# Output product of the last chunk's leading half: rounded parts and a transposition in place of the plain product

## The chip, the cores and the metric

The kernel runs on one core of one Trainium2 chip. The metric is the device time of one execution in microseconds (us). The kernel before takes 173.25 us, the median of 3 runs (172.97 to 173.73). All work of the change lies in the last 18 us.

## The reference

The input `u` is 8 x 256 x 128 (batch, tokens, features). A first part (projections q, k, v, two causal convolutions, an output projection, the residual and a layer norm) makes `x`. The second part, the one touched here, is

```
h = silu(x W1^T s1) * (x W2^T s2)       # 128 -> 512
h = gelu(h H1^T sh1)                    # 512 -> 512
h = gelu(h H2^T sh2)                    # 512 -> 512
out = layernorm(x + (h W3^T) s3)        # 512 -> 128
```

with ternary weights times a factor, and one scale per output feature. All arrays are float32.

## The kernel before

**Tiling.** The 2048 tokens are four chunks of 512, numbered 0 to 3, each of four tiles of 128 tokens. `tok[:, c, 0, :]` holds chunk `c` with tokens on the partitions; the hidden activations lie the other way, with features on the partitions and the 512 tokens of a chunk along the free dimension, as `KB` = 4 blocks of 128 features.

**Rounded parts.** A rounded float32 matmul (`wr`, the weights rounded, which loses nothing where they are ternary times a power of two) streams one column a cycle. So that the activations keep their precision, each block is split: `hi` (ScalarE, line 565) copies the block into a rounded tile `hidden[slot][:, 0]`, `lo` (VectorE, line 685; GpSimd for a few, line 446) subtracts that from the unrounded block into `hidden[slot][:, 1]`. A product then takes 4 blocks x 2 parts = 8 matmuls (`products`, line 879), and the wait for `lo` stands ahead of both matmuls of its block (`lows`).

**Steps.** Each engine works off a list of steps in an order written out by hand (`PE_ORDER`, `DVE_ORDER`, `ACT_ORDER`, `POOL_ORDER`); a step waits on semaphores of the others, and what stands behind a waiting step waits too. `hid L c o` is output block `o` of hidden product `L` (1 or 2) of chunk `c`, 512 columns wide; `act` applies the gelu into a ring of four tiles (line 545). `@d` names the PSUM bank. The second hidden product of the last chunk (3) is cut in two halves of 256 tokens: `hidh half ob` is 8 matmuls of 256 columns, and `acth half ob` (line 571) writes the gelu unrounded into `last`, which lies in the room of `toep`. Half 1 (tokens 256 to 511) is worked off first, half 0 afterwards, but for its first block.

**Output product, two ways.** Chunks 0 to 2 go through `down u` (8 rounded matmuls, features on the partitions), `z u` (ScalarE copies it out with the scale `s3`, line 581), `ztr u` (TensorE transposes it tile by tile, line 924) and `zres u` (VectorE adds the residual, line 708). Both halves of chunk 3 go through `downt half part` (line 916): the unrounded activations are the stationary operand and the scaled weights `w3s` the moving one, so the tokens come out on the partitions and neither `z` nor a transposition is needed; `zres` adds tile by tile (line 701). A float32 matmul appears as two in the trace. For half 1, `downt 1 0` to `downt 1 3` stand one by one between the `hidh` steps; for half 0 they stand at the end.

**Last norm.** Units of `UNITS` are (chunk, first tile, last tile): unit 2 is chunk 2, unit 4 the half 1 of chunk 3, units 3 and 5 one tile each of half 0. After `zres`, VectorE takes the statistics (`zbn`, lines 716 and 719); GpSimd raises the variance to -1/2 for units 0, 1, 2 and 4 (`zrs`, lines 406 and 408), ScalarE and VectorE do it for units 3 and 5 (`zroot` line 589, `zrec` line 724); VectorE normalises (`nrm1`, line 734) and SyncE stores the unit (line 382). The end of VectorE's list is `zres 2; zbn 2; nrm1 2; zres 4; zbn 4; nrm1 4; zres 3; zbn 3; zres 5; zbn 5; zrec 3; nrm1 3; zrec 5; nrm1 5`.

Of the kernel before, what the change touches and what calls it, by code (L numbers as in the profile page):

```python
# [5 lines left out]
F32 = mybir.dt.float32  # L6
# [3 lines left out]
ALU = mybir.AluOpType  # L10
# [12 lines left out]
CW = CT * P  # L23
# [10 lines left out]
RING = 4  # L34
# [3 lines left out]


UNITS = ((0, 0, CT), (1, 0, CT), (2, 0, CT), (3, 0, 1), (3, CT // 2, CT), (3, 1, 2))  # L40
TOLD = {3: (0, 3), 4: (1, 3), 5: (0, 7)}
HW = CW // 2
LAST = CHUNKS - 1


SLOT = {(0, 0): 0, (1, 0): 1, (2, 0): 0, (0, 1): 1, (1, 1): 0, (2, 1): 1,
        (0, 2): 0, (0, 3): 2, (1, 2): 1, (1, 3): 0, (2, 2): 2}

BEFORE = {(2, 0): (0, 0), (0, 1): (1, 0), (1, 1): (2, 0), (2, 1): (0, 1), (0, 2): (1, 1), (1, 2): (2, 1),
          (1, 3): (0, 2), (2, 2): (0, 3)}  # L50

# [12 lines left out]
    @0; hid 2 1 1 @6; hid 2 1 2 @7; hid 2 1 3 @5; x1tr 3 @2; up 2 0 @41; up 2 1 @03; down 1 @6; up 2 2 @75; up 2  # L66
    3 @14; ztr 1 @0; up 3 0 @36; up 3 1 @25; up 3 2 @71; up 3 3 @40; hid 1 2 0 @3; hid 1 2 1 @6; hid 1 2 2 @2;
    hid 1 2 3 @5; hid 1 3 0 @1; hid 1 3 1 @7; hid 1 3 2 @3; hid 1 3 3 @0; hid 2 2 0 @4; hid 2 2 1 @6; hid 2 2 2
    @2; hid 2 2 3 @5; hidh 0 0 @1; hidh 1 0 @7; down 2 @3; downt 1 0 @04; hidh 1 1 @6; ztr 2 @2; hidh 1 2 @5;
    downt 1 1; hidh 1 3 @1; downt 1 2; hidh 0 1 @7; downt 1 3; hidh 0 2 @3; hidh 0 3 @6; downt 0 0 @25;  # L70
    downt 0 1-7
"""
DVE_ORDER = """
    qkve 0-1; kk; qkve 2-3; mul 0 3; mul 0 1-2; mulx 0 2; mul 0 0; mulx 0 1; mulx 0 3; qkve 4-8; mulx 0 0; qkve
# [7 lines left out]
    qy 3 6; ys 3 6; qy 3 7; w3s; ys 3 7; zres 0; zbn 0; nrm1 0; lo 1 1 0-2; res 3; lo 1 1 3; bn 3; x1l 2; lo 2 1  # L82
    0-3; gate 0 2 0-1; x1l 3; gate 0 2 2; lo 0 2 0; gate 0 2 3; zres 1; gate 0 3 0; lo 0 2 2; zbn 1; lo 0 3 0;
    gate 0 3 1-2; nrm1 1; gate 0 3 3; lo 0 3 2; lo 1 2 0-2; lo 1 3 0; lo 1 2 3; lo 1 3 1-3; lo 2 2 0-3; zres 2;
    zbn 2; nrm1 2; zres 4; zbn 4; nrm1 4; zres 3; zbn 3; zres 5; zbn 5; zrec 3;
    nrm1 3; zrec 5; nrm1 5
"""
ACT_ORDER = """
# [6 lines left out]
    2 0; act 0 2 3; hi 0 2 1; act 0 3 0; hi 0 2 2-3; act 0 3 1; hi 0 3 0; act 0 3 2-3; act 1 2 0; hi 0 3 1-3; hi  # L95
    1 2 0; act 1 2 1-2; hi 1 2 1; act 1 2 3; hi 1 2 2; act 1 3 0; hi 1 3 0; hi 1 2 3; act 1 3 1; hi 1 3 1; act 1
    3 2; hi 1 3 2; act 1 3 3; hi 1 3 3; act 2 2 0; hi 2 2 0; act 2 2 1; hi 2 2 1; act 2 2 2; hi 2 2 2; act 2 2
    3; hi 2 2 3; acth 0 0; acth 1 0; z 2; acth 1 1-3; acth 0 1-3; zroot 3;
    zroot 5
"""  # L100
POOL_ORDER = """
# [23 lines left out]
def build(nc, a):  # L125
# [6 lines left out]
    nth = {}  # L132
# [16 lines left out]
    with ExitStack() as ctx:  # L149
# [161 lines left out]
        acts = [s[1:] for s in act_steps if s[0] == "act"]  # L311
        place = {b: n for n, b in enumerate(acts)}

        def ring_of(b):
            return ring[:, place[b] % RING, :]

        def tiles(c):
            return tok[:, c, 0, :].rearrange("p (b e) -> p b e", b=CT)
# [11 lines left out]
        def zres_no(u):  # L330

            order = [s[1] for s in dve_steps if s[0] == "zres"]
            return sum(UNITS[v][2] - UNITS[v][1] if UNITS[v][0] == LAST else 1 for v in order[:order.index(u) + 1])

        def zbn_tiles(u):
            order = [s[1] for s in dve_steps if s[0] == "zbn"]
# [124 lines left out]
        def _(act):  # L461
# [5 lines left out]
            for s in act_steps:  # L467
# [35 lines left out]
                elif s[0] == "wround":  # L503
                    i = s[1]
                    act.wait_ge(wsum_ready, nth["wsum", i])
                    nc.scalar.activation(wr[:, i * SEG:(i + 1) * SEG], w[:, i * SEG:(i + 1) * SEG], ACT.Copy)\
                        .then_inc(wr_ready, 1)
                elif s[0] == "wflag":
                    src = full(act, ("wtest",))
                    nc.scalar.activation(wflag[:, 1:], src[0:1, 0:SEGS], ACT.Copy, accum_out=wflag[:, 0:1])\  # L510
                        .then_inc(wflag_ready, 1)
                elif s[0] == "yT":
                    c = s[1]
                    src = full(act, ("ytr", c))
                    if c >= 2:
                        full(act, ("wo", c - 2))
                    nc.scalar.activation(yT[:, c % 2, :], src, ACT.Copy).then_inc(yT_ready, 1)
                elif s[0] == "nrm":
                    c = s[1]
                    act.wait_ge(mrs_ready, nth["rs", c])  # L520
                    m = rstd[:, 0, c, 2, :]
                    nc.scalar.activation(m, m, ACT.Copy, scale=-1.0).then_inc(nmrs_ready, 1)
                    act.wait_ge(nmrs_ready, nth[s])
                    for i in range(CT):
                        t = tiles(c)[:, i, :]
                        nc.scalar.activation(t, t, ACT.Identity, bias=m[:, i:i + 1], scale=rstd[:, 0, c, 1, i:i + 1])\
                            .then_inc(norm0_ready, 1)
                elif s[0] == "x1h":
                    c = s[1]
                    src = full(act, ("x1tr", c))  # L530
                    if c >= 2:
                        act.wait_ge(made["up"], 2 * upto("up", c - 2))
                    nc.scalar.activation(x1T[:, 0, c % 2, :], src, ACT.Copy).then_inc(x1h_ready, 1)
                elif s[0] == "act":
                    layer, c, ob = b = s[1:]
                    if layer == 0:
                        src, func = full(act, ("up", c, ob), 0), ACT.Silu
                    else:
                        src, func = full(act, ("hid", layer, c, ob)), ACT.Gelu
                    scale = scales[:, 0 if layer == 0 else 1 + layer, ob:ob + 1]  # L540
                    if nth[s] == 1:
                        act.wait_ge(loaded["small"], 16 * SMALL)
                    if place[b] >= RING:
                        lows(act, acts[place[b] - RING])
                    nc.scalar.activation(ring_of(b), src, func, scale=scale).then_inc(act_ready, 1)  # L545
                elif s[0] == "hi":
                    layer, c, ob = b = s[1:]
                    if layer == 0:
                        act.wait_ge(gate_ready, nth["gate", 0, c, ob])
                    else:  # L550
                        act.wait_ge(act_ready, nth[("act",) + b])
                    slot, old = SLOT[layer, c], BEFORE.get((layer, c))
                    if old is None:

                        if slot == 2:
                            act.wait_ge(made["head"], upto("head", 2))
                        elif slot == 1:
                            act.wait_ge(addx_ready, max(nth["addx", 3, r, 2] for r in (0, 1)))
                        else:
                            full(act, ("inv", 2, 1))  # L560
                    elif old[0] < 2:
                        act.wait_ge(made["hid"], max(nth["hid", old[0] + 1, old[1], o] for o in range(KB)))
                    else:
                        act.wait_ge(made["down"], max(nth["down", u] for u, x in enumerate(UNITS) if x[0] == old[1]))
                    nc.scalar.activation(hidden[slot][:, 0, ob, :], ring_of(b), ACT.Copy).then_inc(hi_ready, 1)  # L565
                elif s[0] == "acth":
                    _, half, ob = s
                    src = full(act, ("hidh", half, ob))
                    act.wait_ge(made["head"], upto("head", LAST))
                    cols = slice(half * HW, (half + 1) * HW)  # L570
                    nc.scalar.activation(last[:, ob, cols], src[:, cols], ACT.Gelu, scale=scales[:, 3, ob:ob + 1])\
                        .then_inc(last_ready, 1)
                elif s[0] == "z":
                    u = s[1]
                    _, lo, hi = UNITS[u]
                    src = full(act, ("down", u))
                    if u < 2:
                        full(act, ("inv", 3, 1))
                    else:
                        full(act, ("ztr", u - 2))  # L580
                    nc.scalar.activation(z[:, u % 2, lo * P:hi * P], src[:, lo * P:hi * P], ACT.Copy,
                                         scale=s3[:, 0:1]).then_inc(z_ready, 1)
                elif s[0] == "zroot":
                    u = s[1]
                    c, lo, hi = UNITS[u]
                    act.wait_ge(mv1_ready, zbn_tiles(u))
                    if nth[s] == 1:
                        act.wait_ge(const_ready, 6)
                    nc.scalar.activation(rstd[:, 1, c, 0, lo:hi], mv[:, 1, c, lo:hi, 1], ACT.Sqrt, bias=eps[:, 0:1])\
                        .then_inc(root_ready, 1)  # L590
# [3 lines left out]
        def _(dve):  # L594
# [3 lines left out]
            for s in dve_steps:  # L598
# [82 lines left out]
                elif s[0] == "lo":  # L681
                    b = s[1:]
                    dve.wait_ge(hi_ready, nth[("hi",) + b])
                    t = hidden[SLOT[b[:2]]]
                    v.tensor_tensor(t[:, 1, b[2], :], ring_of(b), t[:, 0, b[2], :].bitcast(F32), ALU.subtract)\  # L685
                        .then_inc(lo_ready, 1)
                elif s[0] == "w3s":
                    dve.wait_ge(made["head"], upto("head", LAST))
                    dve.wait_ge(loaded["small"], 16 * SMALL)
                    for i in range(SEGS):  # L690
                        dve.wait_ge(loaded[f"w{i}"], 16)
                    v.tensor_tensor(w3s, w[:, NW - KB * P:].rearrange("p (k e) -> p k e", k=KB),
                                    s3_row[:].unsqueeze(1).broadcast_to([P, KB, P]), ALU.mult).then_inc(w3s_ready, 1)
                elif s[0] == "zres" and UNITS[s[1]][0] == LAST:
                    u = s[1]
                    _, lo, hi = UNITS[u]
                    half, part = TOLD[u]
# [41 lines left out]
        def _(pe):  # L739
            def into(s, which=0):  # L740

                before = previous[s, which]
                if before:
# [34 lines left out]
                    elif old[0] == "hidh":  # L778
                        pe.wait_ge(last_ready, nth[("acth",) + i])
                    elif old[0] == "downt":  # L780
                        pe.wait_ge(zres_ready, zres_no((5, 4)[i[0]]))
                return psum[:, bank[s][which], :]

            def attention(s):
# [236 lines left out]
```

## Time and profile before

| | |
|---|---|
| median of 3 runs | 173.25 us |
| the profiled execution's own time | 173.3 us |
| its span, first to last instruction | 171.5 us |
| granted TensorE clock | 1.00 |
| busy: TensorE, VectorE, ScalarE, GpSimd | 164.6, 124.8, 101.2, 78.9 us |

The span leaves out 1.8 us that lie around it (173.3 less 171.5). Start times below are counted from the span's start. TensorE's matmuls overlap in the records (each lasts longer than the distance to the next), so the distance of two starts is the pace, not the duration.

### The profile page before, as it was taken

Reading aid. Unit: us, or ns where it says so; the run is one execution under the profiler, and the core shown is the slowest. Engines: PE = TensorE matmul, PEld = TensorE weight load, DVE = VectorE, ACT = ScalarE, POOL = GpSimd, SP = SyncE. Lnnn points to the kernel's source line nnn. Section 1 sums busy time; section 2 is a strip of 40 time slices with the busy share of each in tenths; the row PEclk is TensorE's granted clock in tenths of the full one; section 3 lists DMA queues with packets and bytes.
Section 4 is the critical chain, followed back from the end, with each engine's and each line's share of the span. In section 5 each row is a group of like instructions: output and inputs, shape, how many; then the busy total and the mean of one; then the engine's idle time right before and its main releaser. Section 6 shows DMA issues by size and latency. Waiting matters only on the chain.

```text
span 171.5 us, 2546 instructions
## 1 busy us (share of the span) xinstructions
PE 164.6 (96%) x792; PEld 131.9 (77%) x792; DVE 124.8 (73%) x259; ACT 101.2 (59%) x166; POOL 78.9 (46%) x88
## 2 busy tenths in 40 slices
PE   7899998999999999999999999999999999999990
PEld 2677575657988875888888888888888888889990
DVE  0349999999999997992535989674469984431573
ACT  2260699011115319655469994777999988674361
POOL 2007699999998994990200542204007640000220
PEclk9999999999999999999999999999999999999999
DMA  4999994011000000000000000010000100000022
GB/s 122 303 297 423 301 287 135 0 24 41 0 0 4 0 0 0 2 0 4 0 0 2 0 4 0 0 61 0 4 0 2 59 4 0 0 0 4 0 69 65
DMA packets 8271, 9.51 MB, mean 55 GB/s; under 512 B 896, under 2 KB 6208, under 8 KB 8256
## 3 DMA queue, kind: packets, MB, share of 16 engines
q1 hardware_dynamic: 7968, 9.06, 16.7%
q10 hardware_dynamic: 288, 0.25, 0.5%
q8 instruction: 9, 0.15, 0.5%
q14 instruction: 6, 0.05, 0.1%
HBM read 8.23 MB, written 1.07 MB: 54 GB/s over the span
## 4 chain that ended last, share of the span: by engine, by line
PE 73%; DVE 8%; POOL 6%; DMA 4%; issue 3%; ACT 3%; ACTq 1%; POOLq 0%; DVEq 0%
PE psum L879 42%; PE psum L839 13%; PE psum L838 6%; POOL xs_b L428 4%; DMA kd<-in_kd 4%; PE psum L824 3%; DVE prod_a L626 2%; PE psum L811 2%; PE psum L855 2%; DVE tok L734 1%; PE psum L804 1%; POOL rstd L408 1%; DVE stats L716 1%; DVE xs_a L626 1%; PE psum L924 1%
## 5 line engine op out<-in xcount | busy, mean ns | idle before, releaser
L879 PE MATMUL psum<-hidden,wr 128*128 128x512 f32 (+1 forms) x312 | 67.6, 372 | 0.0
L879 PEld LDWEIGHTS psum<-hidden,wr 128*128 128x128 f32 x312 | 54.2, 188 | 9.7 <-POOL hidden L446 0.2
L685 DVE TENSOR_TENSOR hidden<-ring,hidden 128x512 fp32r<-128x512 f32 x36 | 27.0, 763 | 23.3 <-ACT hidden L565 23.3
L545 ACT ACTIVATE ring<-psum,scales 128x512 f32<-128x512 f32 x44 | 29.8, 687 | 18.8 <-PE psum L879 18.4
L565 ACT ACTIVATE hidden<-ring 128x512 fp32r<-128x512 f32 x44 | 26.7, 629 | 2.7 <-DVE ring L679 2.2
L440 POOL TENSOR_TENSOR kv<-tok,k 128x512 f32<-128x512 f32 x16 | 16.7, 1069 | 19.1 <-PE psum L839 16.8
L645 DVE TENSOR_REDUCE y<-qy 128x64 f32<-128x512 f32 x32 | 20.7, 670 | 0.1
L636 DVE TENSOR_TENSOR qy<-psum,tok 128x512 f32<-128x512 f32 x32 | 20.7, 673 | 0.0
L446 POOL TENSOR_TENSOR hidden<-ring,hidden 128x512 fp32r<-128x512 f32 x8 | 11.8, 1483 | 18.7 <-ACT hidden L565 18.7
L839 PE MATMUL psum<-kv,toep 128*128 128x256 f32 x64 | 19.0, 379 | 0.0
L406 POOL TENSOR_SCALAR rstd<-mv 128x4 f32<-128x4 f32 (+1 forms) x8 | 2.2, 278 | 33.8 <-DVE mv L719 27.4
L879 PE MATMUL psum<-x1T,wr 128*128 128x512 f32 x64 | 17.1, 406 | 0.2 <-ACT k L495 0.2
L879 PEld LDWEIGHTS psum<-x1T,wr 128*128 128x128 f32 x64 | 11.7, 188 | 2.9 <-ACT k L495 0.7
L839 PEld LDWEIGHTS psum<-kv,toep 128*128 128x128 f32 x64 | 12.2, 190 | 1.7
L679 DVE SCALAR_TENSOR_TENSOR ring<-psum,scales,ring 128x512 f32<-128x512 f32 x16 | 11.6, 743 | 2.1 <-ACT ring L545 2.1
L611 DVE TENSOR_TENSOR tok<-psum,bqkv 128x384 f32<-128x384 f32 x16 | 8.0, 546 | 6.3 <-PE psum L804 6.3
L495 ACT ACTIVATE k<-psum 128x512 f32<-128x512 f32 x4 | 2.4, 592 | 15.8 <-PE psum L824 15.8
L545 ACT ACT_TABLE_LOAD x8 | 10.3, 1283 | 0.1
L804 PE MATMUL psum<-wx,xTb 128*128 128x256 f32 x32 | 9.7, 384 | 0.0
L838 PE MATMUL psum<-kv0a,toep 128*128 128x256 f32 x32 | 9.5, 379 | 0.0
L838 PE MATMUL psum<-kv0b,toep 128*128 128x256 f32 x32 | 9.5, 379 | 0.0
L440 POOL TENSOR_TENSOR kv0a<-tok,k 128x512 f32<-128x512 f32 x8 | 9.2, 1182 | 0.0
(96 smaller groups left out, 238.5 us busy)
## 6 DMA issues: line engine op xcount, KB each, us to landing
w<-in_w SPq DMA_DIRECT2D x4, 704.0 KB, 8.8
toep<-lags_out SPq DMA_DIRECT2D x8, 256.0 KB, 5.6
tok<-in_x SPq DMA_DIRECT2D x4, 256.0 KB, 3.3
wx<-in_xT SPq DMA_DIRECT2D x3, 256.0 KB, 6.1
out_x<-tok SPq DMA_DIRECT2D x3, 256.0 KB, 2.0
spec<-in_spec SPq DMA_DIRECT2D x1, 385.0 KB, 5.9
wx<-in_first SPq DMA_DIRECT2D x1, 320.0 KB, 4.3
bqkv<-in_bqkv ACTq DMA_DIRECT2D x1, 192.0 KB, 4.4
```

The lines of the kernel that those rows point to most:

```text
L440: g.tensor_tensor(kv_of(c, p).rearrange("p (n j i) -> p n j i", j=NH, i=NH), vs, ks, ALU.mult)\
L446: g.tensor_tensor(t[:, 1, b[2], :], ring_of(b), t[:, 0, b[2], :].bitcast(F32), ALU.subtract)\
L545: nc.scalar.activation(ring_of(b), src, func, scale=scale).then_inc(act_ready, 1)
L565: nc.scalar.activation(hidden[slot][:, 0, ob, :], ring_of(b), ACT.Copy).then_inc(hi_ready, 1)
L636: v.tensor_tensor(qy[:, n % 2].rearrange("p (n j i) -> p n j i", j=NH, i=NH), src.rearrange("p (n j i) -> p n j i", j=NH, i=NH), qs, ALU.m ...
L645: v.tensor_reduce(y[:, c % 2, :, p * PW:(p + 1) * PW], qy[:, n % 2].rearrange("p (b m n) -> p b m n", b=CT, m=PW), AX.X, ALU.add)\
L679: v.scalar_tensor_tensor(out=ring_of(b), in0=src, scalar=scales[:, 1, ob:ob + 1], in1=ring_of(b), op0=ALU.mult, op1=ALU.mult).then_inc(gat ...
L685: v.tensor_tensor(t[:, 1, b[2], :], ring_of(b), t[:, 0, b[2], :].bitcast(F32), ALU.subtract)\
L804: nc.tensor.matmul(out[:, 0:2 * P], xTb[:, t, :], wqkv[:, 0:2 * P], start=True, stop=True)\
L838: nc.tensor.matmul(head(out), t[:, P:], head(kv_of(c - HALF, p)), start=True, stop=False)
L839: ins = nc.tensor.matmul(head(out), t[:, 0:P], head(kv_of(c, p)), start=(c < HALF), stop=True)
L879: ins = nc.tensor.matmul(out, wt, xt, start=(i == 0), stop=(i == len(todo) - 1))
```

## The change

The half 1 of chunk 3 leaves the plain path. After each `acth 1 o` ScalarE also makes the rounded part (`hi 2 3 o`, now 256 columns, out of `last`), VectorE makes the rest (`lo 2 3 o`), and unit 4 goes through `down 4`, `z 4`, `ztr 4` and the undivided `zres 4`. `downt 1 0` to `downt 1 3` go away. TensorE now does all of half 1's hidden products first, then half 0's, with `down 4` ahead of `hidh 0 3` and `ztr 4` behind it. In VectorE's list `lo 2 3 0-1` stand ahead of `nrm1 2` and `lo 2 3 2-3` behind it. The rounded parts lie in slot 1, in which the rounded parts of chunk 2's second layer were.

```
 UNITS = ((0, 0, CT), (1, 0, CT), (2, 0, CT), (3, 0, 1), (3, CT // 2, CT), (3, 1, 2))
-TOLD = {3: (0, 3), 4: (1, 3), 5: (0, 7)}
+TOLD = {3: (0, 3), 5: (0, 7)}
 SLOT: + (2, 3): 1      BEFORE: + (2, 3): (1, 2)
PE_ORDER
-    @2; hid 2 2 3 @5; hidh 0 0 @1; hidh 1 0 @7; down 2 @3; downt 1 0 @04; hidh 1 1 @6; ztr 2 @2; hidh 1 2 @5;
-    downt 1 1; hidh 1 3 @1; downt 1 2; hidh 0 1 @7; downt 1 3; hidh 0 2 @3; hidh 0 3 @6; downt 0 0 @25;
-    downt 0 1-7
+    @2; hid 2 2 3 @5; hidh 1 0 @7; hidh 1 1 @1; down 2 @3; hidh 1 2 @6; ztr 2 @2; hidh 1 3 @5;
+    hidh 0 0 @1; hidh 0 1 @7; hidh 0 2 @0; down 4 @4; hidh 0 3 @6; ztr 4 @3; downt 0 0 @25; downt 0
+    1-7
DVE_ORDER
-    zbn 2; nrm1 2; zres 4; zbn 4; nrm1 4; zres 3; zbn 3; zres 5; zbn 5; zrec 3;
+    zbn 2; lo 2 3 0-1; nrm1 2; lo 2 3 2-3; zres 4; zbn 4; nrm1 4; zres 3; zbn 3; zres 5; zbn 5; zrec 3;
ACT_ORDER
-    3; hi 2 2 3; acth 0 0; acth 1 0; z 2; acth 1 1-3; acth 0 1-3; zroot 3;
+    3; hi 2 2 3; acth 1 0; z 2; hi 2 3 0; acth 1 1; hi 2 3 1; acth 1 2; hi 2 3 2; acth 1 3; hi 2 3 3;
+    acth 0 0-1; z 4; acth 0 2-3; zroot 3;
+        def cut_of(b):
+            return slice(HW, CW) if b[:2] == (2, LAST) else slice(0, CW)
         def ring_of(b):
-            return ring[:, place[b] % RING, :]
+            return last[:, b[2], HW:] if b[:2] == (2, LAST) else ring[:, place[b] % RING, :]
hi
+                    elif b[:2] == (2, LAST):
+                        act.wait_ge(last_ready, nth["acth", 1, ob])
-                    nc.scalar.activation(hidden[slot][:, 0, ob, :], ring_of(b), ACT.Copy).then_inc(hi_ready, 1)
+                    nc.scalar.activation(hidden[slot][:, 0, ob, cut_of(b)], ring_of(b), ACT.Copy).then_inc(hi_ready, 1)
lo
-                    v.tensor_tensor(t[:, 1, b[2], :], ring_of(b), t[:, 0, b[2], :].bitcast(F32), ALU.subtract)\
+                    cut = cut_of(b)
+                    v.tensor_tensor(t[:, 1, b[2], cut], ring_of(b), t[:, 0, b[2], cut].bitcast(F32), ALU.subtract)\
zres
-                elif s[0] == "zres" and UNITS[s[1]][0] == LAST:
+                elif s[0] == "zres" and s[1] in TOLD:
into(), the wait before a bank that downt held
-                        pe.wait_ge(zres_ready, zres_no((5, 4)[i[0]]))
+                        pe.wait_ge(zres_ready, zres_no(5))
```

## Rows read from the trace of the kernel before

**Rows 1.** The page: span, busy time by engine.

```profile
span 171.5 us, 2546 instructions
PE 164.6 (96%) x792; PEld 131.9 (77%) x792; DVE 124.8 (73%) x259; ACT 101.2 (59%) x166; POOL 78.9 (46%) x88
PEclk9999999999999999999999999999999999999999
```

**Rows 2.** Chain that ended last, 130 to 172 us: start, us, engine and line.

```profile
158.67 0.45 PE psum L924 x4
...
162.49 1.11 DVE tok L734 x4
163.60 0.41 DVE tok L701 x2
...
165.10 0.76 POOLq L149
...
165.88 0.60 DVE tok L734 x2
166.48 0.21 DVE tok L701
```

**Rows 3.** Timeline of TensorE, 135 to 172 us.

```profile
157.12 0.60 PE L916 MATMUL psum<-toep 128*128 128x128 f32 x4
157.48 1.19 PE L879 MATMUL psum<-hidden,wr 128*128 128x256 f32 x8
158.51 0.60 PE L924 MATMUL psum<-ident,z 128*128 128x128 f32 x4
158.87 1.19 PE L879 MATMUL psum<-hidden,wr 128*128 128x256 f32 x8
...
160.26 1.20 PE L879 MATMUL psum<-hidden,wr 128*128 128x256 f32 x8
...
165.05 2.11 PE L916 MATMUL psum<-toep 128*128 128x128 f32 x16
```

**Rows 4.** Timeline of ScalarE, 153.2 to 168.4 us; in brackets idle before.

```profile
157.32 0.69 ACT L581 ACTIVATE z<-psum,s 128x512 f32<-128x512 f32 x1 [1.37 <-PE psum L879]
...
164.30 0.47 ACT L571 ACTIVATE toep<-psum,scales 128x256 f32<-128x256 f32 x1 [0.93 <-PE psum L879]
165.25 0.47 ACT L571 ACTIVATE toep<-psum,scales 128x256 f32<-128x256 f32 x1 [0.48 <-PE psum L879]
```

**Rows 5.** Timeline of VectorE, 154 to 169 us.

```profile
159.15 0.69 DVE L708 TENSOR_TENSOR tok<-psum,tok 128x512 f32<-128x512 f32 x1 [3.51 <-PE psum L924]
...
160.66 0.36 DVE L719 BATCH_NORM_AGGREGATE mv<-stats 128x2 f32<-128x6 f32 x4
...
163.52 0.48 DVE L701 TENSOR_TENSOR tok<-psum,tok 128x128 f32<-128x128 f32 x2
...
164.44 0.30 DVE L719 BATCH_NORM_AGGREGATE mv<-stats 128x2 f32<-128x6 f32 x2
...
166.40 0.29 DVE L701 TENSOR_TENSOR tok<-psum,tok 128x128 f32<-128x128 f32 x1
...
167.20 0.29 DVE L701 TENSOR_TENSOR tok<-psum,tok 128x128 f32<-128x128 f32 x1
...
168.60 0.35 DVE L734 TENSOR_SCALAR tok<-tok,mv,rstd 128x128 f32<-128x128 f32 x1
```

**Rows 6.** Groups by shape, whole span: busy us, mean ns of one.

```profile
L701 DVE TENSOR_TENSOR tok<-psum,tok 128x128 f32<-128x128 f32 x4 | 1.1, 286 | 0.0
L611 DVE TENSOR_TENSOR tok<-psum,bqkv 128x384 f32<-128x384 f32 x16 | 8.0, 546 | 6.3 <-PE psum L804 6.3
L486 ACT ACTIVATE xTb<-wx 128x256 f32<-128x256 f32 x2 | 0.8, 417 | 1.9 <-DMA wx<-in_first 1.1 <-DMA wx<-in_xT 0.8
```

**Rows 7.** Timeline of VectorE, 110 to 112 us: an earlier norm followed by `lo`.

```profile
110.06 1.12 DVE L734 TENSOR_SCALAR tok<-tok,mv,rstd 128x128 f32<-128x128 f32 x4 [1.47 <-POOL rstd L408]
111.09 1.29 DVE L685 TENSOR_TENSOR hidden<-ring,hidden 128x512 fp32r<-128x512 f32 x2
```

**Rows 8.** Timeline of GpSimd, 128 to 169 us.

```profile
132.75 0.65 POOL L406 TENSOR_SCALAR rstd<-mv 128x4 f32<-128x4 f32 x1
133.48 1.03 POOL L408 TENSOR_TENSOR rstd<-rstd,halves 128x4 f32<-128x4 f32 x1
...
161.11 0.22 POOL L406 TENSOR_SCALAR rstd<-mv 128x4 f32<-128x4 f32 x1 [21.99 <-DVE mv L719]
161.42 1.04 POOL L408 TENSOR_TENSOR rstd<-rstd,halves 128x4 f32<-128x4 f32 x1
```

**Rows 9.** Timeline of VectorE, 130 to 135 us: `lo` beside GpSimd's first step.

```profile
132.30 0.36 DVE L719 BATCH_NORM_AGGREGATE mv<-stats 128x2 f32<-128x6 f32 x4
132.58 0.73 DVE L685 TENSOR_TENSOR hidden<-ring,hidden 128x512 fp32r<-128x512 f32 x1
...
134.55 0.60 DVE L734 TENSOR_SCALAR tok<-tok,mv,rstd 128x128 f32<-128x128 f32 x2
```

**Rows 10.** Waits of TensorE's matmuls, whole span: us, times, longest.

```profile
PE psum L839 <- DVE prod_a L626: 0.7, 1, 0.7
```

More of the change, by code:

```diff
@@ L46 @@
 SLOT = {(0, 0): 0, (1, 0): 1, (2, 0): 0, (0, 1): 1, (1, 1): 0, (2, 1): 1,
-        (0, 2): 0, (0, 3): 2, (1, 2): 1, (1, 3): 0, (2, 2): 2}
+        (0, 2): 0, (0, 3): 2, (1, 2): 1, (1, 3): 0, (2, 2): 2, (2, 3): 1}
 BEFORE = {(2, 0): (0, 0), (0, 1): (1, 0), (1, 1): (2, 0), (2, 1): (0, 1), (0, 2): (1, 1), (1, 2): (2, 1),
-          (1, 3): (0, 2), (2, 2): (0, 3)}
+          (1, 3): (0, 2), (2, 2): (0, 3), (2, 3): (1, 2)}
 PE_ORDER = """
@@ L332, in zres_no @@
             order = [s[1] for s in dve_steps if s[0] == "zres"]
-            return sum(UNITS[v][2] - UNITS[v][1] if UNITS[v][0] == LAST else 1 for v in order[:order.index(u) + 1])
+            return sum(UNITS[v][2] - UNITS[v][1] if v in TOLD else 1 for v in order[:order.index(u) + 1])
         def zbn_tiles(u):
```

## The prediction

> **What bounds the kernel now.** I read the page first: TensorE is busy 164.6 of 171.5 us at a granted clock of 1.00 in every slice [rows 1], so up to the last few us every matmul taken away is time won. Then the chain that ended last, over the stretch of the change. There TensorE stops being the end at 159.12 us, when the transposition of chunk 2's output product is done. From there the chain is VectorE's list with two waits on GpSimd: `nrm1 2` begins at 162.49, `zres 4` follows it at once, `nrm1 4` begins at 165.88 when GpSimd is done, and then `zres 3`, `zbn 3`, `zres 5`, `zbn 5` and the last two norms run with no gap worth a name, to 168.95 [rows 2, 5]. The reader is to see that `zres 3` comes at 166.40, right behind `nrm1 4`, though its matmuls were done before: VectorE's list holds it. `zres 5` at 167.20 comes 0.03 us after TensorE's last matmul (165.05 + 2.11 = 167.16) [rows 3, 5]: the two engines arrive together, so TensorE alone can win next to nothing at the very end. What decides is when `nrm1 4` can start, and that hangs on `zres 4`, which today starts at 163.52.
>
> **TensorE's own time.** Gone are `downt 1 0` to `downt 1 3`. One round of 8 matmuls of 256 columns plus one `downt` step takes 160.26 - 158.87 = 1.39 us [rows 3]; a round without `downt` takes 165.25 - 164.30 = 0.95 us by ScalarE's starts [rows 4]; so a `downt` step is 0.44, four are 1.76 us. Added are `down 4`, 8 matmuls of 256 columns, 0.95 us, and `ztr 4`, two transpositions at (0.60 - 0.27)/3 = 0.11, 0.22 us [rows 3] (0.27 is the length of one). TensorE is to do 1.76 - 1.17 = 0.59 us less. That is the gain that the change can bring if nothing stalls.
>
> **The head of the tail.** Two `hidh` steps stand ahead of `down 2` in both lists, so `z 2` still ends at 157.32 + 0.69 = 158.01 [rows 4]. Behind `down 2` (which ends where `downt 1 0` begins, 157.12) only `hidh 1 2` stands, to 158.07. `ztr 2` can begin at about 158.15 instead of 158.51, 0.36 earlier. `zres 2` then begins at 159.15 - 0.36 = 158.79, and the last aggregate of `zbn 2` ends at 161.02 - 0.36 = 160.66 [rows 3, 5].
>
> **`hi` on ScalarE.** Four copies of 256 columns, 0.42 us each by the copy of that size [rows 6]; they stand in waits of 0.9 us for TensorE [rows 4], and the first can go at 157.9, the last at about 160.4. None is on the path; without that cover they would cost 1.7 us.
>
> **`lo 2 3 0-1` on VectorE.** No row has a subtraction of 256 columns. Between 128 columns at 0.286 us and 384 at 0.546 [rows 6] lies 0.42, which I take (ends 0.29 and 0.69), and 0.33 from one start to the next. The two run from about 160.54 to 161.29, inside the wait for GpSimd. But they meet GpSimd's first step. `L406` takes 0.22 us alone and took 0.65 where a `lo` was running: there the last aggregate ended at 132.66 and `nrm1 1` began at 134.55, 1.89 us later, against 162.49 - 161.02 = 1.47 now [rows 5, 8, 9]. Two `lo` of 256 columns last as long (0.75 us) as the one of 512 there (0.73). I take the 1.89: `nrm1 2` begins at 160.66 + 1.89 = 162.55. Ends: 1.47, if the two don't meet, and 2.3, if GpSimd slips in between the two `lo` and holds up the second by the better part of its 1.04 us.
> The Trainium skill, "SBUF — State Buffer", section "Who interferes with whom", says that a VectorE instruction with two SBUF inputs and a GpSimd instruction that reads SBUF exclude each other, the one that starts first holding the read port until it ends. By that rule the 0.65 is a wait and not chance, and the long value holds here; without it the short value would, and the time would be 0.4 us less.
>
> **`lo 2 3 2-3` behind `nrm1 2`.** Their inputs are there from about 160.8, but in VectorE's list they stand behind the norm that waits for GpSimd. Four norms take 111.09 - 110.06 = 1.03 us to the next start [rows 7]: `lo 2 3 2` runs from 163.58 to 164.00, `lo 2 3 3` ends at 164.33.
> `down 4` on TensorE waits for them. TensorE gets there at 158.15 + 0.44 (`ztr 2`) + 4 x 0.95 (`hidh 1 3`, `0 0`, `0 1`, `0 2`) = 162.4, does the four matmuls of blocks 0 and 1 (0.5) and stands still from 162.9 to about 164.1. Behind it on TensorE are `hidh 0 3`, `ztr 4` and all of `downt 0`. Block 3 starts after 164.33, plus 0.15 for loading the weights (estimate: between nothing and the 0.19 of one load, from the load's place ahead of its matmul), so 164.48; two matmuls are 0.24; `hidh 0 3` 164.72 to 165.68. Without the stall it would have ended at 164.3. The 0.59 us that TensorE saved is spent and 0.6 more with it.
>
> **`z 4`, `ztr 4`, `zres 4`.** `z 4` (0.47) runs beside `hidh 0 3`, hidden. `ztr 4`: 165.68, both done at 166.06. `zres 4`, 256 columns, 166.10 to 166.52 (0.42 as above; ends 0.29 and 0.69). Now: 163.52. So it is 2.6 us later, because `ztr 4` stands behind the seventh and eighth `hidh`, where `downt 1 3` stood behind the sixth, and by the stall.
> Statistics: from the end of `zres 4` (now 163.60 + 0.41 = 164.01) to the end of the last aggregate (164.74) 0.73 us, then GpSimd to `nrm1 4` 165.88 - 164.74 = 1.14 [rows 2, 5]. `nrm1 4` begins at 166.52 + 0.73 + 1.14 = 168.39, against 165.88. By then `downt 0` is long done (165.90 + 16 x 0.11 = 167.7), `acth 0 3` with it (166.4), and so is the table load for `zroot`. But `zres 3` and all that follows stand behind `nrm1 4`: the 1.14 us of GpSimd used to be covered by TensorE's last matmuls and is now laid bare.
>
> **The sum.** From `nrm1 4` to the end of the last norm is 168.95 - 165.88 = 3.07 us, of which 0.04 was the wait for TensorE: 3.03. The last norm ends at 168.39 + 3.03 = 171.42, 2.47 later than 168.95. What follows (stores, end of the program: 171.5 - 168.95 = 2.55) stays. Span 174.0 us, and with the 1.8 around it **175.8 us** against this execution's 173.3. The median of the runs is 173.25, so the same number stands against it: slower by 1.4%.
> By its parts: 1.2 us is the later place of `ztr 4`, 0.8 the wait of `lo 2 3 2-3` for the norm, 0.4 the meeting with GpSimd's step. Unknown costs: -0.42 or +0.4 for that meeting, -0.15 or +0.04 for the restart, -0.1 or +0.3 each for the small `lo` and `zres`. The likeliest case runs from 175.0 to 176.5.
>
> **Rivals.**
> *The stall doesn't come (0.11).* If `lo 2 3 2-3` were ready by 163.3, because GpSimd's root or the norms were quicker than in any row, TensorE would go through: `hidh 0 3` to 164.33, `ztr 4` done at 164.7, `zres 4` at 164.8, 1.3 us later than now: 173.3 + 1.3 = 174.6. Against it: GpSimd's two steps take 1.3 us in both their rows [rows 8].
> *The shorter TensorE list wins (0.05), the other side.* The place is the end of the chain: `zres 5`, which now meets TensorE's last matmul within 0.04. If VectorE's list didn't hold `zres 3` back, the end would follow TensorE, 0.59 us earlier, 172.7 us. It decides if `zres 4` can start by about 163.0. For it: TensorE is 96% busy, and the list is shorter. Against it: `ztr 4` is issued behind `hidh 0 3`, which can't end before 164.3.
> *Both cancel (0.06).* If `downt 0` and not `nrm1 4` released the tail and the stall were as long as the saving, the time would stay, 173.3. It needs `nrm1 4` by 165.9 or so, that is `zres 4` by 163.5.
> *TensorE's clock falls in the stall (0.04).* It is 1.2 us of standing still, the longest in TensorE's work after its first products. The longest wait of the kind now is 0.7, and the clock stayed at 1.00 [rows 1, 10]. At half speed `hidh 0 3` and `ztr 4` would take 1.2 us more: 177.0.
> The Trainium skill, "TensorE: Matmul & The Clock Gate", section "Part 1: The HAM clock gate", says that an idle TensorE drops to the lower of its two levels; no row here shows one.
>
> **How the numbers follow.** The forecast has 0.74. What a measurement of this kernel can tell from no change is about 0.5%, 0.87 us, so slower means over 174.1: the forecast, the case without a stall and that with the clock, 0.89. Within 0.5%: 0.06. Faster: 0.05. The range from 174.5 to 176.6 holds the forecast and the case without a stall, 0.85 less the little of the forecast's edges.
>
> **What would show it.** In the trace after: TensorE idle for about 1.1 us near 163 to 164.1, put down to VectorE's `lo`; GpSimd's first step for unit 2 at 0.6 us instead of 0.22; `nrm1 2` at 162.5; the two-tile `zres 4` at 166.1; `nrm1 4` at 168.4, after a wait on GpSimd, with TensorE done before; in the chain that ended last, TensorE up to about 166.1 and GpSimd behind it. The prediction is wrong if `zres 4` begins before 164, if `lo 2 3 2-3` run before `nrm1 2` starts, or if the tail behind `nrm1 4` turns out shorter than 3.0 us.

## The result and the profile after

The changed kernel takes 175.21 us (median of 6 runs, 174.87 to 176.14) against 172.97 us before (6 runs, 172.82 to 173.73): ratio 1.0128, 95% interval 1.0106 to 1.0151, slower. The forecast was 175.8 with a range from 174.5 to 176.6.

The profiled execution took 176.14 us, the longest of the six; its tail begins 0.42 us late (`z 2` at 157.74 instead of 157.32). The new order of steps isn't the reason: in e1, e2 and e4 below, with the same lists up to there, `z 2` is at 157.14 to 157.16. So the tails are compared below from the start of `z 2`.

The page: span, busy time, granted clock.

```profile
span 174.3 us, 2547 instructions
PE 164.5 (94%) x786; PEld 131.7 (76%) x786; DVE 126.2 (72%) x262; ACT 102.7 (59%) x171; POOL 79.0 (45%) x88
PEclk9999999999999999999999999999999999999998
```

The span is 2.8 us longer, with TensorE's busy time the same to 0.1 us [rows 1]. The timeline of TensorE's matmuls, after [rows 3]; lines 887, 932 and 924 are 879, 924 and 916 of before:

```profile
158.49 0.65 PE L932 MATMUL psum<-ident,z 128*128 128x128 f32 x4
158.90 4.56 PE L887 MATMUL psum<-hidden,wr 128*128 128x256 f32 x36
164.13 1.79 PE L887 MATMUL psum<-hidden,wr 128*128 128x256 f32 x12 [0.68 <-DVE hidden L693]
165.76 0.38 PE L932 MATMUL psum<-ident,z 128*128 128x128 f32 x2
165.98 1.95 PE L924 MATMUL psum<-toep 128*128 128x128 f32 x16
```

The bracket is the idle time before: 36 matmuls (four `hidh` steps and the first half of `down 4`), then TensorE waits for VectorE's `lo`, then the 12 that are left. In weights the wait is 0.89 us. The timeline of VectorE, after [rows 5]:

```profile
159.18 0.69 DVE L716 TENSOR_TENSOR tok<-psum,tok 128x512 f32<-128x512 f32 x1 [3.11 <-PE psum L932]
159.90 0.87 DVE L724 BATCH_NORM_STATS2 stats<-tok 128x6 f32<-128x128 f32 x4
160.69 0.36 DVE L727 BATCH_NORM_AGGREGATE mv<-stats 128x2 f32<-128x6 f32 x4
160.97 0.73 DVE L693 TENSOR_TENSOR hidden<-toep,hidden 128x256 fp32r<-128x256 f32 x2
162.63 1.12 DVE L742 TENSOR_SCALAR tok<-tok,mv,rstd 128x128 f32<-128x128 f32 x4 [0.93 <-POOL rstd L413]
163.66 0.75 DVE L693 TENSOR_TENSOR hidden<-toep,hidden 128x256 fp32r<-128x256 f32 x2
166.18 0.42 DVE L716 TENSOR_TENSOR tok<-psum,tok 128x256 f32<-128x256 f32 x1 [1.76 <-PE psum L932]
...
168.49 0.60 DVE L742 TENSOR_SCALAR tok<-tok,mv,rstd 128x128 f32<-128x128 f32 x2 [1.15 <-POOL rstd L413]
169.00 0.28 DVE L709 TENSOR_TENSOR tok<-psum,tok 128x128 f32<-128x128 f32 x1
...
171.12 0.34 DVE L742 TENSOR_SCALAR tok<-tok,mv,rstd 128x128 f32<-128x128 f32 x1
```

The second pair of `lo` stands behind the four norms. Its first half ends at 164.08, and TensorE goes on at 164.13; its second half ends at 164.41, and only then can the last 2 matmuls of `down 4` start. `zres 4` is at 166.18 (163.52 before). GpSimd's 1.15 us ahead of `nrm1 4` now hold `zres 3`, whose matmuls had ended two microseconds earlier. GpSimd's timeline for unit 2, after [rows 8]:

```profile
161.14 0.30 POOL L411 TENSOR_SCALAR rstd<-mv 128x4 f32<-128x4 f32 x1 [21.59 <-DVE mv L727]
161.53 1.06 POOL L413 TENSOR_TENSOR rstd<-rstd,halves 128x4 f32<-128x4 f32 x1
```

0.30 us, not the 0.65 that the forecast took. And the chain that ended last, after, in which the two hand-overs stand side by side [rows 2]:

```profile
162.63 1.12 DVE tok L742 x4
163.75 0.34 DVE hidden L693
164.09 0.04 issue
164.13 1.79 PE psum L887 x12
165.92 0.23 PE psum L932 x2
166.15 0.02 issue
166.18 0.44 DVE tok L716
...
167.70 0.76 POOLq L150
```

The timeline of SyncE, for the last store, in which one more difference shows: the issue of a store takes 0.33 us where nothing disturbs it, and this one took 1.13.

```profile
171.49 1.13 SPq L387 DMA_DIRECT2D out_x<-tok  x1
```

### The profile page after: what moved, and what is told of

Its sections match the earlier page's. It is cut to its first block, busy times and chain, and to the rows that moved or that the text cites. A ratio compares the mean times of both kernels' runs of the same rounds, so it can differ in the third digit from the quotient of the medians.

```text
span 174.3 us, 2547 instructions
## 1 busy us (share of the span) xinstructions
PE 164.5 (94%) x786; PEld 131.7 (76%) x786; DVE 126.2 (72%) x262; ACT 102.7 (59%) x171; POOL 79.0 (45%) x88
## 4 chain that ended last, share of the span: by engine, by line
PE 69%; DVE 13%; POOL 6%; DMA 4%; issue 3%; ACT 2%; ACTq 1%; POOLq 0%; DVEq 0%
PE psum L887 42%; PE psum L847 12%; PE psum L846 6%; POOL xs_b L433 4%; DMA kd<-in_kd 4%; DVE tok L618 3%; DVE prod_a L633 2%; PE psum L832 2%; PE psum L863 2%; DVE tok L742 1%; DVE prod_b L633 1%; DVE xs_a L633 1%; POOL rstd L413 1%; DVE stats L724 1%; PE psum L819 1%
## 5 line engine op out<-in xcount | busy, mean ns | idle before, releaser
L887 PEld LDWEIGHTS psum<-hidden,wr 128*128 128x128 f32 x320 | 55.2, 189 | 10.7 <-DVE hidden L693 0.9
```

The costliest lines, as they stand in the source:

```text
L887: ins = nc.tensor.matmul(out, wt, xt, start=(i == 0), stop=(i == len(todo) - 1))
```

## Experiments

Each was timed in 5 rounds beside the kernel before (medians; 172.9 us before in the first four, 172.8 in the next four, 173.0 in the last four). Two stretches of the profiled executions, read from their timelines, carry most verdicts: A, from the start of `z 2` to the end of the last norm; B, from there to the end of the span. They leave out what varies from one execution to the next ahead of the changed stretch. Each comes from one execution, so what counts is whether it repeats. A does: in the five pairs of kernels whose steps up to the last norm are the same (before and e12, changed and e14, e7 and e11, e6b and e13, e2 and e9) it agrees within 0.013 us. B repeats only in the last four kernels, and the execution of the changed kernel was the slowest of its six.

| kernel | time | A | B |
|---|---|---|---|
| before | 172.97 | 11.63 | 2.57 |
| changed | 175.21 | 13.72 | 2.81 |
| e1 all `lo` ahead of the norm | 174.19 | 12.70 | 2.37 |
| e2 `nrm1 4` last | 174.96 | 12.46 | 3.42 |
| e3 before, `downt 1 3` late | 175.19 | 13.30 | 2.74 |
| e4 one `lo` of 512 columns | 175.62 | 13.98 | 2.36 |
| e7 e1 and earlier places | 174.16 | 11.73 | 3.51 |
| e6b e7, `nrm1 4` between | 174.15 | 11.43 | 3.95 |
| e9 e2, one store | 175.31 | 12.46 | 3.37 |
| e10 early, `nrm1 4` last, one store | 174.50 | 11.58 | 3.84 |
| e12 before, no unused branch | 172.33 | 11.64 | 2.01 |
| e14 changed, no unused branch | 174.75 | 13.72 | 2.01 |
| e11 e7, no unused branch | 172.70 | 11.74 | 2.01 |
| e13 e6b, no unused branch | 172.23 | 11.43 | 2.01 |

### e1: does the stall cost?

```
-    zbn 2; lo 2 3 0-1; nrm1 2; lo 2 3 2-3; zres 4;
+    zbn 2; lo 2 3 0-3; nrm1 2; zres 4;
```

> The changed kernel with all four subtractions of unit 4 (lo 2 3 0-3) ahead of nrm1 2. Theory (TensorE stands still in down 4 for the two that are queued behind the norm): the idle time of TensorE near 163.3 to 164.1 us (0.7 to 0.9) goes, zres 4 starts 0.9 earlier, time 175.2 - 0.9 = 174.3. Rival (the stall is covered, the end is set by the place of ztr 4 and by GpSimd's wait alone): 175.2.

174.19 us (ratio 1.0081, 1.0049 to 1.0112). TensorE's timeline has no wait left:

```profile
158.29 6.00 PE L887 MATMUL psum<-hidden,wr 128*128 128x256 f32 x48
164.13 0.38 PE L932 MATMUL psum<-ident,z 128*128 128x128 f32 x2
```

A falls by 1.02 us, the time by 1.02 (B falls too, by 0.44, which the medians don't show). The stall, and with it the queue behind `nrm1 2`, is 1.0 us of the slowdown. The meeting with GpSimd is in this 1.0 as well: `nrm1 2` is no longer ahead of anything that TensorE waits for.

This trace also shows the two engines side by side. VectorE's and GpSimd's timelines:

```profile
160.37 1.40 DVE L693 TENSOR_TENSOR hidden<-toep,hidden 128x256 fp32r<-128x256 f32 x4
```

```profile
160.93 1.06 POOL L413 TENSOR_TENSOR rstd<-rstd,halves 128x4 f32<-128x4 f32 x1
```

The third and fourth `lo` (161.02 to 161.43 and 161.35 to 161.77) ran inside GpSimd's second step and took 0.42 us each, as long as the pair behind the norm in the changed kernel, where GpSimd is idle. So nothing of VectorE's is seen to be held up by that step (the spans of GpSimd's records are rough, the durations on VectorE aren't).

### e3: does the place cost, without any rounded part?

```
-    hidh 0 1 @7; downt 1 3; hidh 0 2 @3; hidh 0 3 @6; downt 0 0 @25;
+    hidh 0 1 @7; hidh 0 2 @3; hidh 0 3 @6; downt 1 3; downt 0 0 @25;
```

> The kernel before, with downt 1 3 moved from behind hidh 0 1 to behind hidh 0 3: no rounding, no added work, only the last step of half 1 at a later place of TensorE's list. Theory (the lateness of zres 4 by itself costs): TensorE reaches it at about 164.6, zres 4 starts at about 165.2 instead of 163.5, time 173.0 + 1.7 = 174.7. Rival (the cost comes from the rounded parts and their waits only): 173.0.

175.19 us (1.0119, 1.0071 to 1.0167), A + 1.67 us, in a kernel that does exactly the work of before. VectorE's timeline:

```profile
165.05 0.49 DVE L701 TENSOR_TENSOR tok<-psum,tok 128x128 f32<-128x128 f32 x2 [1.66 <-PE psum L916]
...
167.43 0.60 DVE L734 TENSOR_SCALAR tok<-tok,mv,rstd 128x128 f32<-128x128 f32 x2 [1.14 <-POOL rstd L408]
```

A late `zres 4` by itself makes such a slowdown. The time rose by 2.26, 0.56 more than the 1.7 of the forecast; 0.17 of that is in B. The rest is in neither stretch: the kernel before took 173.3 us in its profiled execution, 0.37 above its median here, and this one 174.93, 0.26 below, with a tail that began 0.22 earlier.

### e2: is GpSimd's wait laid bare?

```
-    zres 4; zbn 4; nrm1 4; zres 3; zbn 3; zres 5; zbn 5; zrec 3;
+    zres 4; zbn 4; zres 3; zbn 3; zres 5; zbn 5; nrm1 4; zrec 3;
```

> The changed kernel with nrm1 4 moved behind zbn 5. Theory (GpSimd's 1.14 us between zbn 4 and nrm1 4 is laid bare, since zres 3 and all behind it stand after nrm1 4): zres 3 starts right behind zbn 4, about 167.3 instead of 169.0 in the trace of the changed kernel; the last norm ends 1.4 earlier; time 173.8, up to 174.3 if the 128 KB store of unit 4, now issued later, lands last. Rival (TensorE's last matmuls set the end): no change, 175.2.

VectorE's timeline:

```profile
166.47 0.30 DVE L727 BATCH_NORM_AGGREGATE mv<-stats 128x2 f32<-128x6 f32 x2
166.69 0.26 DVE L709 TENSOR_TENSOR tok<-psum,tok 128x128 f32<-128x128 f32 x1
```

A falls by 1.26 us (1.4 expected), `zres 3` follows `zbn 4` at once. But the time falls only to 174.96 (1.0126, 1.0071 to 1.018): the wait is shown, the gain isn't paid out. B grew by 0.61, and the time fell by 0.25, 0.4 less than A and B together say; the two intervals overlap, so the times by themselves show no gain. This was the first sign of something that neither theory held.

### e4: what does the meeting with GpSimd hang on?

```
-    zbn 2; lo 2 3 0-1; nrm1 2;
+    zbn 2; lo 2 3 1; nrm1 2;        # this step does blocks 0 and 1, 2 x 256 columns
```

> The changed kernel with lo 2 3 0 and lo 2 3 1 as one instruction of 2 x 256 columns. In the trace of the changed kernel GpSimd's first step took 0.30 us and ended 0.08 after the first of the two ended. Theory (GpSimd's step is held to the end of the one instruction that it meets): it now ends 0.08 after one of 0.7 us, takes 0.6 us, nrm1 2 comes 0.3 later relative to the last aggregate (1.89 instead of 1.57), time 175.5. Rival (the meeting costs nothing, the 0.65 us seen before had another cause): 0.22 to 0.30 us, time 175.2.

175.62 us (1.0161, 1.0113 to 1.021). The timelines of VectorE and of GpSimd:

```profile
160.12 0.36 DVE L733 BATCH_NORM_AGGREGATE mv<-stats 128x2 f32<-128x6 f32 x4
160.40 0.66 DVE L696 TENSOR_TENSOR hidden<-toep,hidden 128x512 fp32r<-128x512 f32 x1
162.30 1.11 DVE L748 TENSOR_SCALAR tok<-tok,mv,rstd 128x128 f32<-128x128 f32 x4 [1.24 <-POOL rstd L415]
```

```profile
160.57 0.57 POOL L413 TENSOR_SCALAR rstd<-mv 128x4 f32<-128x4 f32 x1 [21.56 <-DVE mv L733]
```

GpSimd's step ends at 161.14, 0.08 behind the end of the `lo` (161.06); with two of 256 it ended at 161.44, 0.08 behind the first of them (161.37). From the last aggregate to `nrm1 2` it is 1.82 us here, 1.58 in the changed kernel, 1.47 before. A is 0.26 longer (the time 0.41, which the intervals don't separate). So the meeting is real, and it lasts to the end of the one instruction that is met, not of the run of them.

### e7, e6b, e9, e10: earlier places, and where the gain goes

e7 is e1 with

```
-    hidh 0 2 @0; down 4 @4; hidh 0 3 @6; ztr 4 @3; downt 0 0 @25;
+    down 4 @4; hidh 0 2 @0; ztr 4 @3; hidh 0 3 @6; downt 0 0 @25;
```

> The changed kernel with lo 2 3 0-3 ahead of nrm1 2 and with down 4 and ztr 4 one place earlier each in TensorE's list (down 4; hidh 0 2; ztr 4; hidh 0 3). Theory (the place of ztr 4 and the stall are the whole cost, the rounded parts cost nothing by themselves): zres 4 starts within 0.4 us of the kernel before (counted from z 2), nrm1 4 too; time 173.2, which is the kernel before within 0.3. Rival (the rounded path has a cost of its own): above 174.

The timelines of TensorE and of VectorE:

```profile
164.33 2.11 PE L924 MATMUL psum<-toep 128*128 128x128 f32 x16
```

```profile
163.57 0.42 DVE L716 TENSOR_TENSOR tok<-psum,tok 128x256 f32<-128x256 f32 x1 [0.44 <-PE psum L932]
165.88 0.60 DVE L742 TENSOR_SCALAR tok<-tok,mv,rstd 128x128 f32<-128x128 f32 x2 [1.15 <-POOL rstd L413]
```

A is 11.73 us, within 0.11 of before: place and stall are all of A's lengthening but 0.11. TensorE's last matmul ends 9.32 us after the start of `z 2` (166.44 - 157.12), against 9.84 before (167.16 - 157.32): the shorter list is 0.52 us shorter, but VectorE's list doesn't use it. The time is 174.16 all the same (1.0076, 1.0046 to 1.0106): B is 3.51. Expected 173.2, missed by a microsecond, in B.

e6b is e7 with `zbn 4; zres 3; zbn 3; nrm1 4; zres 5; zbn 5`.

> As the kernel with the earlier places, and nrm1 4 moved between zbn 3 and zres 5. Theory: zres 3 and zbn 3 (0.7 us) cover most of GpSimd's 1.14 us, TensorE's list is 0.6 us shorter than in the kernel before, so the last norm ends 0.3 to 0.5 earlier than there: 172.6. Rival (TensorE's last matmuls or the stores decide): 173.0 or above.

A 11.43, 0.2 less than before, as the shorter TensorE list allows; time 174.15 (1.0076, 1.0051 to 1.0102), B 3.95. Expected 172.6, missed by 1.5; the gain in A is again swallowed whole.

e9 is e2 with the three stores of chunk 3 made into one:

```
+                if c == LAST and norm1_tiles(u) < CHUNKS * CT:
+                    continue
+                if c == LAST:
+                    lo, hi = 0, CT
```

> The changed kernel with nrm1 4 behind zbn 5, and the three stores of chunk 3 as one of 256 KB at the end. With three stores the last norm ended at 169.6 and the span at 173.0, 3.4 us later, where 2.5 to 2.9 are usual; the last store landed 2.6 us after its issue instead of 1.3. Theory (three stores issued within 1.3 us of each other get in each other's way): one store of 256 KB lands 2.0 after its issue, as for chunks 0 to 2, the span ends 2.5 after the last norm, time 174.0. Rival (the landing is slow for another reason, or the larger store is as slow): 174.9.

175.31 us (1.0148, 1.0098 to 1.0198; 174.0 expected), B 3.37 as in e2 (3.42). Stores that crowd each other aren't the cause; this theory fell.

e10 joins the earlier places, `nrm1 4` last and the one store.

> The earlier places, nrm1 4 behind zbn 5, and one store for chunk 3. Theory: nothing of GpSimd's 1.14 us is left bare, the last norm ends at TensorE's last matmul plus 2.3 (about 0.5 earlier than in the kernel before), the one store lands as fast as two small ones: 172.5. Rival (the store of 256 KB that starts only at the end costs more than the bunched ones): 173.3.

174.50 us (1.0088, 1.006 to 1.0115), A 11.58, B 3.84. Neither came true: the time is about 2 us above the theory and more than 1 above the rival, for a reason that neither side named.

What B holds can be seen in the waits of SyncE, for e7 and then for e11 (below), at the same last norm within 0.4 us:

```profile
SPq L150 <- DMA out_x<-tok: 2.8, 1, 2.8
```

```profile
SPq L150 <- DMA out_x<-tok: 1.3, 1, 1.3
```

and in the DMA packets of e7 (queue, start to end in us, read from the trace's packet records):

```
store of unit 5, 120 of its 128 packets        to 170.06
instruction fetch, one packet of 16 KB    169.67 to 170.90
the last 8 packets of the store           170.88 to 171.35
```

One packet of instructions took 1.2 us, and the last 8 packets of the store (a sixteenth, as if one of 16 DMA engines had been held) came out the moment it was done. The packet records name no engine; that it is the same one is read from the times, which agree in four traces: the late packets start 0.01 to 0.02 us before the recorded end of the fetch in e7, e6b, e10 and e2. TensorE itself isn't what the end waits for: it was done with its list and the branch at 169.06, three microseconds before the store landed (171.98). The fetch comes after TensorE's branch over the code for unrounded weights, which is not taken (165.1 to 168.9 us). In e2, e6b and e10 the same pattern stands: a fetch from 170.5, 169.4 and 169.4 us, 8 to 16 store packets behind it; in e9 the fetch (170.5 to 171.7) lies over the one store, which ran to 172.7. The kernel before escapes: two earlier fetches (165.96 to 167.66 and 166.80 to 168.85 us) lie over the 128 KB store of unit 4, which took 3.7 us to land with the end still far off, the branch ends only at 170.4, and its last fetch starts at 171.18, 0.05 us after the last store has landed. In the variants whose TensorE list ends earlier this fetch lies on the last store.

In the changed kernel the fetch (171.32 to 172.25) does its harm in another way: it lies over the issue of the last store, which took 1.13 us instead of 0.33 and ended at 172.62, 0.37 behind the fetch. In e1, e3 and e4 the last issue (0.69, 1.06 and 0.68 us) also ended 0.36 to 0.37 behind the fetch. The issue before it took 0.33 us in all three, though it began or ended inside the fetch; only the next one was drawn out. The last store landed 1.26 us after the end of its issue in all four, as where nothing disturbs it.

### e11, e13, e12, e14: without the unused branch

```
-            with pe.Else():
-                for s in pe_steps[start:]:
-                    attention(s)
-                    feed_forward(s, False)
```

e11 is e7, e13 is e6b, e12 the kernel before, e14 the changed kernel, each without these lines.

> The changed kernel with lo 2 3 0-3 ahead of nrm1 2 and down 4, ztr 4 one place earlier (it took 174.16), and now TensorE's other branch (the same steps on unrounded weights, not taken with these inputs) left out of the program. With it the last norm ended at 168.85 as in the kernel before, but the last store landed 3.1 us after its issue: TensorE's branch over the unused code ran from 165.1 to 168.9, a 16 KB fetch of instructions followed at 169.67 to 170.89, and 8 packets of the store came only at 170.88. Theory (these packets wait behind the fetch): the fetch goes or moves, the store lands 1.3 to 1.9 after its issue, time 173.1. Rival (landing is slow for another reason): 174.1.

> The kernel with nrm1 4 between zbn 3 and zres 5 and the earlier places (174.15, its last store landed 3.5 us after its issue), without the unused branch. Theory: the last norm ends 0.4 us earlier than in the one above and now that shows in the time: 172.7. Rival: 174.1.

> The kernel before without the unused branch, as a control. In its trace a fetch of 16 KB hit the store of unit 4 (landed 3.7 us after its issue, long before the end) and none hit the last store. Theory: no change, 172.8 (0.3 either way). Rival (the unused code costs every program alike, about 1 us): 171.8.

> The changed kernel without the unused branch. In its trace the fetch ran at 171.32 to 172.25 beside the last two stores; from the last norm to the end it took 2.85 us against 2.55 before. Theory: these 0.3 to 0.4 us go, the rest of the cost (the lateness of zres 4) stays: 174.9. Rival (the whole slowdown comes from the fetch): 172.9.

172.70 (0.9986, 0.9972 to 1.0001), 172.23 (0.9963, 0.9948 to 0.9979), 172.33 (0.9967, 0.9956 to 0.9978) and 174.75 us (1.0095, 1.0074 to 1.0116). B is 2.01 us in all four, where it was 2.57 to 3.95 with the branch, and A is that of the twin within 0.013. In the last 4 us of these spans there is no fetch. So the microsecond of e7 is the fetch: e7 to e11 is 1.46 us less (1.63 when each is set against the kernel before timed beside it), and B is 1.50 less. The control missed: e12 was to stay at 172.8 and fell by 0.6, and B by 0.56. Even before, the end was touched: the issue of the next to last store took 0.90 us there and 0.33 in e12. e14 was expected at 174.9, got 174.75. But the fetch is hardly part of what the change costs: without the branch B is 0.80 less in the changed kernel (all of it in that one issue) and 0.56 less in the kernel before, a difference of 0.24, and by the times the change costs 2.24 us with the branch and 2.42 without. The lateness, 2.08 to 2.09 us of A in both pairs, is nearly all. Of the 2.42, 0.3 lie outside the spans, whose medians are 172.6 and 170.5 us; in the trace of e14 a fetch runs at 174.31 to 175.27, behind the end of the span.

The best kernel run is e13, 0.4% faster than before, but e12 is as fast without the rounded path (0.10 us apart, which these runs don't separate). Both leave out the unused code, so no version with the kernel's whole function was found that is faster than before.

## Why the prediction was right

**The lateness of `zres 4`, and `nrm1 4` ahead of `zres 3`.** Right, and the main matter. A grew by 2.09 us; the forecast's steps gave 171.42 - 157.32 = 14.10 for A, measured 13.72. e7 and e1 share it out by taking parts away: 1.02 for the queue behind `nrm1 2` and the meeting with GpSimd in front of it, 0.96 for the places of `down 4` and `ztr 4`, 0.11 for the rest. The forecast had 1.2 (0.8 and 0.4) for the first and 1.2 for the place. e3 shows the place alone, in the old kernel.

**TensorE's saving.** Right: 0.59 us less to do was the forecast, and in e7 TensorE's last matmul comes 0.52 us earlier after `z 2` (9.32 against 9.84). Only 0.2 of it reaches A, in e6b and e13, where `nrm1 4` stands behind `zbn 3`.

**The stall.** Its place and cause were as forecast, its length wasn't: 1.1 to 1.2 us were said, 0.89 in the weights and 0.68 in the matmuls came. It began when it should (5.1 us after the start of `z 2` TensorE is at `down 4`, forecast and measured) and ended 0.4 early: 0.31 is the meeting with GpSimd, 0.10 the restart, which was taken at 0.15 us and took 0.05 (164.08 to 164.13).

**The meeting with GpSimd.** A wrong size. The step "two `lo` of 256 columns last as long as the one of 512 there" took the run of instructions for one; GpSimd gets in behind the first. 0.42 us was added, 0.11 measured (1.58 - 1.47); with one instruction of 512 it is 0.35 (e4). The rows had it: there GpSimd's step ended at 133.40, 0.09 us behind the end of its `lo` (133.31) [rows 8, 9]. The Trainium skill, "SBUF — State Buffer", "Who interferes with whom", calls the shared port pair an exclusive lock, and a VectorE instruction with two SBUF inputs one that contends with GpSimd's reads; that the one that came first keeps it for the whole instruction is said there of VectorE's two-port modes. Where VectorE came first, e4 and the changed kernel show the same for the subtraction; where GpSimd came first, e1 doesn't show it: two subtractions ran at their usual 0.42 us inside its step of 1.06. So the long end of the forecast (2.3 us, the second `lo` held up by that step) has no support in these traces either.

**Small terms.** `lo` 0.39 and 0.42, `zres` of 256 columns 0.42, `hi` 0.42 and hidden, GpSimd to `nrm1 4` 1.15: as forecast.

**The end of the program.** "What follows stays" at 2.55 was a step without a row behind it, and it failed: B went from 2.57 to 2.81 here, and to 3.95 in the variants. By luck its error is the opposite of the one in A: the forecast had A 0.38 too long and the end 0.26 too short, so that its rise of 2.5 us lies nearer to the measured 2.24 than the parts deserve. The rest of the distance from 175.8 to 175.21 is the start: 173.3 was the profiled execution's time, 172.97 is the median.

**The signs.** One of the three signs of being wrong did appear, by a hair: the tail behind `nrm1 4` was to be no shorter than 3.0 us and took 2.97 (168.49 to 171.46), with the steps in the forecast's order. That `zres 4`, `nrm1 2` and `nrm1 4` stand within 0.1 us of the forecast's clock times (166.18, 162.63 and 168.49) is luck as well; counted from `z 2` they came 0.3 us earlier than forecast.

**The rivals.** "The stall doesn't come" was given 174.6; e1, where it is taken away, took 174.19. The reading held against it, 1.3 us for GpSimd's two steps in both rows, is right for one of them only: the other has 0.65 + 1.03 = 1.68 [rows 8]. "The shorter TensorE list wins" needed `zres 4` by about 163.0; it came at 166.18, and even e7 with its early places gained nothing on before. The clock didn't fall in the stall: it stayed at 1.00, the upper of its two levels, from 162 to 166 us, by the windows of the changed kernel. (In e7 it stood at 0.50 from 169.0 to 171.4, when TensorE had no work left.)

```profile
162.00:166.00 4.00, 3.32 (x28) 3.08 (x27) 1.78 (x6) 1.35 (x4) 0.59 (x1) 1.00 0.17 66
```

## What to carry to other kernels

Where engines work off fixed lists, price a moved step by what stands in front of it in every list that it enters: here 0.5 us of matmuls were saved, and two subtractions behind a norm that waits for a third engine cost 1.0, and a product and its transposition one place late 1.0 more. A norm that waits for another engine, standing ahead of work that waits for nobody, is harmless only as long as something else is later. And when a shorter chain brings no shorter time, look past the last computing instruction: the gain may be waiting in a store.

## What was not expected of the hardware

A 16 KB instruction fetch is one DMA packet, and the ones near the end took 0.9 to 2.0 us; 8 to 16 packets of a store waited for it (in e7 they came out at 170.88 us, the fetch ended at 170.90), and where the last store was issued beside a fetch, the issue ended 0.36 to 0.37 us behind the fetch (four traces). So the last store landed between 1.6 and 3.5 us after its issue began, with nothing in the store changed. Without the unused branch the stretch from the last norm to the end was 2.01 us four times out of four. With it the fetch started 0.7 to 1.1 us after the branch's record ended; what sets the length of that record (3.3 to 4.6 us) stays open.
